# ScalarE issues the row copies of q's and k's high parts in both layers' first halves

**Profiler page.** The page is one execution under the profiler, slowest core; times in us unless marked ns, Lnnn a source line. Parts: engine busy times, 40 slices in busy tenths (PEclk is TensorE's granted clock), DMA queues, the critical chain, the costliest instruction groups (busy, mean ns, idle before and its releaser), DMA issues.

```text
span 180.3 us, 4241 instructions; the slowest of 8 cores (178.4 to 180.3 us)
## 1 busy us (share of the span) xinstructions
PE 167.3 (93%) x1477; PEld 140.7 (78%) x1477; DVE 144.4 (80%) x326; ACT 110.8 (61%) x213; POOL 95.5 (53%) x136
## 2 busy tenths in 40 slices
PE   5878797999999999999799899999998999999992
PEld 1356686767876679786499799999897989898992
DVE  6998989798999978669999899996374674289782
ACT  5867644877888687977364553265633546654860
POOL 6679794657699757989997965063000011002000
PEclk9999999999999999999999999999999999999999
DMA  6813544574602000900001006607552000000011
GB/s 143 254 68 102 153 122 144 138 157 141 221 1 80 5 0 12 340 1 4 0 4 59 0 4 167 182 2 175 133 151 75 3 5 1 5 0 0 4 58 58
DMA packets 11860, 14.30 MB, mean 79 GB/s; under 512 B 1280, under 2 KB 10688, under 8 KB 11840
## 3 DMA queue, kind: packets, MB, share of 16 engines
q1 hardware_dynamic: 8960, 8.20, 16.4%
q10 hardware_dynamic: 1824, 3.48, 7.1%
q0 software_dynamic: 1056, 2.36, 4.4%
HBM read 7.15 MB, written 0.52 MB: 43 GB/s over the span
## 4 chain that ended last, share of the span: by engine, by line
PE 67%; DVE 10%; POOL 9%; DMA 5%; issue 4%; SPq 2%; ACT 1%; DVEq 0%; POOLq 0%; ACTq 0%
PE ps L923 8%; PE ps L1015 6%; PE ps L889 6%; PE ps L970 6%; DMA rows<-qk 5%; PE ps L850 5%; PE ps L898 4%; PE ps L858 3%; PE ps L853 3%; PE ps L894 3%; PE ps L1028 3%; PE ps L817 2%; POOL ln_rs L710 2%; PE ps L903 2%; PE ps L981 2%
## 5 line engine op out<-in xcount | busy, mean ns | idle before, releaser
L1335 DVE TENSOR_REDUCE negm<-ps 128x4 f32<-128x768 f32 (+4 forms) x40 | 39.5, 1001 | 6.6 <-PE ps L858 3.5
L1108 ACT ACTIVATE work<-ps 128x1024 f32<-128x1024 f32 (+3 forms) x40 | 32.3, 832 | 10.8 <-PE ps L898 6.8
L710 POOL TENSOR_TENSOR ln_rs<-ln_ve,neg_half 128x1 f32<-128x1 f32 x16 | 10.0, 625 | 45.9 <-DVE ln_ve L1221 45.6
L597 POOL TENSOR_TENSOR work<-work,q_neg 128x768 f32<-128x768 f32 (+4 forms) x18 | 17.8, 992 | 12.6 <-DVE work L594 11.5
L1038 ACT ACTIVATE work<-ps 128x256 f32<-128x256 f32 (+3 forms) x34 | 14.4, 435 | 10.2 <-PE ps L923 5.7
L587 POOL TENSOR_TENSOR work<-work,q_maxima 128x768 f32<-128x768 f32 (+4 forms) x18 | 17.8, 991 | 0.0
L850 PE MATMUL ps<-rows 127*128 127x128 f32 (+3 forms) x64 | 16.1, 362 | 1.7 <-DMA rows<-qk 1.7
L923 PE MATMUL ps<-work 128*32 128x256 f32 (+3 forms) x352 | 17.0, 321 | 0.0
L889 PE MATMUL ps<-rows 128*128 128x256 f32 (+1 forms) x96 | 15.9, 292 | 0.0
L781 PE MATMUL ps<-identb 128*128 128x512 bf16 x47 | 13.2, 431 | 2.2 <-POOLq L665 2.2
L591 DVE SCALAR_TENSOR_TENSOR work<-work 128x768 f32<-128x768 f32 (+4 forms) x18 | 13.1, 730 | 2.3 <-ACT work L1172 1.1
(11 more groups left out here) (153 smaller groups left out, 488.4 us busy)
## 6 DMA issues: line engine op xcount, KB each, us to landing
rows<-qk SPq DMA_DIRECT2D x48, 128.0 KB, 2.6
w_first<-in_w_gu POOLq DMA_DIRECT2D x1, 1536.0 KB, 8.2
work<-in_w_att ACTq DMA_DIRECT2D x2, 512.0 KB, 5.1
work<-in_w_qkv ACTq DMA_DIRECT2D x2, 384.0 KB, 5.3
work<-in_w_gu SPq DMA_DIRECT2D x2, 384.0 KB, 5.0
w_gu_h<-in_w_dn POOLq DMA_DIRECT2D x1, 768.0 KB, 6.1
work<-in_w_dn ACTq DMA_DIRECT2D x2, 352.0 KB, 4.5
work<-in_x SPq DMA_DIRECT2D x2, 256.0 KB, 4.1
```

What stands on the lines that cost most here:

```text
L597: return eng.tensor_tensor(blocks(dst), blocks(xn), per_block(q_neg[w], xn.shape[-1] // BLK), ALU.mult)
L710: pool.tensor_tensor(ln_rs[w][:, t:t + 1], ln_ve[w][:, t:t + 1], neg_half[:, :], ALU.pow)\
L1108: act.activation(dst, head_columns(s, n, heads)[:, :, skip:n], ACT.Exp, scale=HD ** -0.5)\
L1335: dve.tensor_reduce(dst, src, AX_X, ALU.max, negate=True).then_inc(sems["max_done"], 1)
```

**Old kernel.**

| | before |
|---|---|
| median of 3 runs (range) | 181.46 us (181.15 to 181.99) |
| profiled execution: time / span | 182.12 us / 180.3 us |
| spans of the 8 cores | 178.4 to 180.3 us |
| granted TensorE clock | 0.998 to 1.000 of full speed |
| TensorE busy | 167.3 us (93%) |
| VectorE busy | 144.4 us (80%) |
| ScalarE busy | 110.8 us (61%) |
| GpSimd busy | 95.5 us (53%) |
| share of the last chain: PE, DVE, POOL, DMA | 67%, 10%, 9%, 5% |
| row copies | 48 issues by SyncE, 128 KB each, median 2.6 us to landing |

**Reference program.**

```python
x = x + attn0(layernorm(x))    # q, k, v = x @ w_qkv.T; softmax(q k^T / 4, causal) v
x = x + ffn0(layernorm(x))     # fp4(silu(fp4(x) Wg) * (fp4(x) Wu)) Wd, all fp4 in blocks of 16
x = x + attn1(layernorm(x))    # the same with biases, allowed = (j <= i) & (i - j < 64), then Wo
x = x + ffn1(layernorm(x))     # silu(x Wg) * (x Wu) @ Wd, weights integer / 127
```

**Change tried.** In attention 0 and 2 the copy of pass 0 (high q, high k) of each group becomes a step `rowsh` of ScalarE, issued into ScalarE's own queue right behind the step that writes the chunk's high parts; it counts on semaphores of its own. SyncE issues the two copies with low parts in one step. Attention 1 and 3 stay as they are.

```diff
     "ACT":
-... qpad.1.1 qk.0.0 kpad.1.0 wq.0.4 v.0 qk.0.1 tpa.1.1 tpa.1.0 tp.1.1 tp.1.0 ...
+... qpad.1.1 qk.0.0 rowsh.0.0 rowsh.0.1 kpad.1.0 wq.0.4 v.0 qk.0.1 rowsh.0.2 rowsh.0.3 tpa.1.1 tpa.1.0 tp.1.1 tp.1.0 ...
-... hq.2.1.4 u.2.3 qk.2.0 hT.2.0 qk.2.1 hT.2.1 hq.2.2.4 hq.2.3.4 ...
+... hq.2.1.4 u.2.3 qk.2.0 rowsh.2.0 rowsh.2.1 hT.2.0 qk.2.1 rowsh.2.2 rowsh.2.3 hT.2.1 hq.2.2.4 hq.2.3.4 ...
     "SP":
-xload.0 wload.0 xload.1 wload.1 rows.0.0 rows.0.1 rows.0.0 rows.0.1 rows.0.2 rows.0.2 rows.0.3 rows.0.3 negmax.0.0
+xload.0 wload.0 xload.1 wload.1 rows.0.0 rows.0.1 rows.0.2 rows.0.3 negmax.0.0
-... rows.2.0 rows.2.0 rows.2.1 rows.2.1 rows.2.3 rows.2.3 rows.2.2 rows.2.2 negmax.2.0
+... rows.2.0 rows.2.1 rows.2.3 rows.2.2 negmax.2.0
...
@@ -314,7 +315,8 @@
         "act1": {"act_ready": 1},
         "wth": {"wt_hi": 1},
         "tpa": {"x_shifted": 1},
-        "rows": {f"rows_in{step[2] if kind == 'rows' else 0}": 48},
+        "rows": {f"rows_in{step[2] if kind == 'rows' else 0}": 48 if i % 2 else 32},
+        "rowsh": {f"rows_high{step[2] if kind == 'rowsh' else 0}": 16},
         "tp": {"xT_ps": 1, "xT_hi": 1, split_of(min(i, 3)): 1, **({"xT_aff": 1} if i == 0 else {})},
         "max": {"scores": 1, "max_done": 1},
         "negmax": {"nm_ps": 1, "nm_round": 1, f"nm_in{par}": 16},
@@ -353,7 +355,7 @@
            "xTF_ps", "gu_ps", "hT_ps", "dn_ps", "dc_done", "wt_ps"],
     "ACT": ["nm_round", "w0_hi", "xT_hi", "qk_hi", "v_ready", "exps", "oT_ready", "oT_hi", "xTF_hi", "tanh_ready", "hT_hi", "h1_hi",
+            ... "rows_high0", "rows_high1", "rows_high2", "rows_high3", ...
     "DVE": ["v_biased", "g_ready", "h1_ready", "stats", "mean", "moments", "statsF", "meanF", "momentsF", "sums_in", "w_zeroed", "xh_ready", "xhF_ready", "xT_ready", "qk_ready", "max_done",
             "o_ready", "oT_split", "x_wo", "qx_max", "qx_floor", "qx1", "qx_sum", "qx3", "qh_max", "qh_floor", "qh1", "qh_sum",
             "qh3", "xTF_ready", "act_ready", "hT_ready", "x_ffn", "wq_max", "wq_floor", "wq1", "wq_sum", "wq3", "w0_lo", "k_padded0", "xT_aff", "xT_first", "v_padded"],
@@ -625,7 +627,7 @@
                     else:
                         sp.wait_ge(*at(f"k_padded{i}", ("kpad", i, c)))
                         sp.wait_ge(*at(f"q_padded{i}", ("qpad", i, c)))
-                    for n in (1, 2) if step in begun else (0,):
+                    for n in (1, 2) if step in begun or i % 2 == 0 else (0,):
                         of_q, of_k = PASSES[n]
                         sp.wait_ge(*at("qk_ready" if of_q or of_k else "qk_hi", ("qk", i, c)))
                         dst = rows[c][n:KX:KX // HD, heads, :, s * HS:(s + 1) * HS].rearrange("d h w n -> d (h w) n")
@@ -840,6 +842,8 @@
                     if k == 0:
                         pe.wait_ge(*at("masks_ready", ("masks", 2 * a)))
                         pe.wait_ge(*at(f"rows_in{g}", ("rows", i, g)))
+                        if half == 0:
+                            pe.wait_ge(*at(f"rows_high{g}", ("rowsh", i, g)))
                     n = job_columns(i, step)[0]
                     cols = head_columns(s, n, len(heads))
                     q, keys = q_rows[half][g // 2][:, heads_of(g), :], k_rows[g // 2][:, heads_of(g), :]
@@ -1065,6 +1069,18 @@
                     else:
                         act.wait_ge(*at("xT_ps", step))
                         copy(xT[0][:, :, of], by_chunk(s)[:, :, of]).then_inc(sems["xT_hi"], 1)
+                elif kind == "rowsh":
+                    g = step[2]
+                    c = g // 2
+                    if a == 0:
+                        act.wait_ge(*at("k_padded0", ("kpad", 0, c)))
+                        act.wait_ge(*at("q_padded0", ("qpad", 0, c)))
+                    else:
+                        act.wait_ge(*at("exp_scores", ("exp", 1, g, len(exp_jobs(1)) - 1)))
+                    act.wait_ge(*at("qk_hi", ("qk", i, c)))
+                    dst = rows[c][0:KX:KX // HD, heads_of(g), :, 0:HS].rearrange("d h w n -> d (h w) n")
+                    src = qk[c][g % 2 * GH * HD:(g % 2 + 1) * GH * HD, 0:3:2, :]
+                    act.dma_start(dst.bitcast(F32), src.bitcast(F32)).then_inc(sems[f"rows_high{g}"], 16)
                 elif kind == "tpa":
                     of, bank = slice(step[2] * P, (step[2] + 1) * P), pr.bank["tp", i, step[2]]
                     act.wait_ge(prep_affine, 16)
@@ -1080,6 +1096,8 @@
                     c = step[2]
                     for g in (2 * c, 2 * c + 1):
                         act.wait_ge(*at(f"rows_in{g}", ("rows", i - 1, g)))
+                        if i % 2:
+                            act.wait_ge(*at(f"rows_high{g}", ("rowsh", i - 1, g)))
                     if a == 0:
                         ins = copy(qk[c][:, 0:3:2, :], by_chunk(s))
                     else:
```

More of the change, by code:

```diff
@@ L157 @@
     "ACT": """
[L158 to L172, removed]
+kpad.1.1 w0.0 qpad.1.0 w0.1 tp.0.0 tp.0.1 qpad.1.1 qk.0.0 rowsh.0.0 rowsh.0.1 kpad.1.0 wq.0.4 v.0 qk.0.1 rowsh.0.2
@@ new lines @@
+rowsh.0.3 tpa.1.1 tpa.1.0 tp.1.1 tp.1.0 wt.0.0 wt.0.1 wload.2 negmax.0.0 wth.0.0 negmax.0.1 wq.1.4 qk.1.0 negmax.0.2
+wth.0.1 qk.1.1 exp.0.0.0 exp.0.0.1 wt.1.0 exp.0.1.0 wth.1.0 wq.2.4 pv.0.0.1 wt.1.1 wload.3 exp.0.2.0 exp.0.1.1 wth.1.1
+bload.0 pv.0.1.1 negmax.0.3 exp.0.2.1 wt.2.0 negmax.1.0 bload.1 wload.4 wth.2.0 wq.3.4 pv.0.2.1 wt.2.1 exp.0.3.0
+wth.2.1 exp.0.3.1 bsplit.0 bsplit.1 v.1 pv.0.3.1 wt.3.0 wth.3.0 negmax.1.1 exp.1.0.0 exp.1.0.2 exp.1.0.1 wt.3.1
+wload.5 exp.1.0.3 wq.4.4 negmax.1.2 exp.1.1.0 wth.3.1 exp.1.1.1 pv.1.0.3 exp.1.1.2 exp.1.1.3 wt.4.0 xq.1.0.4 exp.1.2.0
@@ new lines @@
+exp.1.2.2 pv.1.1.3 wth.4.0 tpF.1.0 negmax.1.3 wq.5.4 exp.1.2.1 exp.1.2.3 xq.1.1.4 u.1.0 u.1.1 exp.1.3.0 pv.1.2.3
+exp.1.3.1 exp.1.3.2 exp.1.3.3 tpF.1.1 hq.1.0.4 pv.1.3.3 wt.4.1 wth.4.1 hq.1.1.4 wt.5.0 u.1.2 wth.5.0 wt.5.1 u.1.3
+hT.1.0 wth.5.1 xq.2.0.4 hT.1.1 tpF.2.0 hq.1.2.4 hq.1.3.4 xq.2.1.4 u.2.0 hT.1.2 u.2.1 hT.1.3 tpF.2.1 biases.0 hq.2.0.4
+u.2.2 tp.2.0 tp.2.1 hq.2.1.4 u.2.3 qk.2.0 rowsh.2.0 rowsh.2.1 hT.2.0 qk.2.1 rowsh.2.2 rowsh.2.3 hT.2.1 hq.2.2.4
+hq.2.3.4 hT.2.2 hT.2.3 negmax.2.0 negmax.2.1 exp.2.0.0 exp.2.0.1 tp.3.0 tp.3.1 exp.2.1.0 negmax.2.2 qk.3.0 exp.2.1.1
@@ L173 @@
+negmax.2.3 qk.3.1 pv.2.0.1 exp.2.2.0 pv.2.1.1 exp.2.2.1 exp.2.3.0 pv.2.2.1 negmax.3.0 exp.2.3.1 pv.2.3.1 negmax.3.1
+exp.3.0.0 tpO.2.0 tpO.2.1 exp.3.0.1 negmax.3.2 pv.3.0.3 exp.3.1.0 negmax.3.3 exp.3.1.1 tpF.3.0 pv.3.1.3 exp.3.2.0
+exp.3.2.1 exp.3.3.0 exp.3.3.1 tpF.3.1 pv.3.2.3 pv.3.3.3 c.3.0 tpO.3.0 c.3.1 tpO.3.1 h1.3.0 c.3.2 h1.3.1 c.3.3 c.3.4
+h1.3.2 tpF.4.0 tpF.4.1 h1.3.3 c.3.5 h1.3.4 c.4.0 c.4.1 h1.3.5 h1.4.0 c.4.2 h1.4.1 c.4.3 h1.4.2 c.4.4 h1.4.3 c.4.5
+h1.4.4 h1.4.5
 """,
@@ L208 @@
     "SP": """
-xload.0 wload.0 xload.1 wload.1 rows.0.0 rows.0.1 rows.0.0 rows.0.1 rows.0.2 rows.0.2 rows.0.3 rows.0.3 negmax.0.0
+xload.0 wload.0 xload.1 wload.1 rows.0.0 rows.0.1 rows.0.2 rows.0.3 negmax.0.0
 negmax.0.1 rows.1.0 rows.1.0 rows.1.1 rows.1.3 negmax.0.2 rows.1.2 rows.1.1 rows.1.2 negmax.0.3 rows.1.3 negmax.1.0
-negmax.1.1 negmax.1.2 negmax.1.3 rows.2.0 rows.2.0 rows.2.1 rows.2.1 rows.2.3 rows.2.3 rows.2.2 rows.2.2 negmax.2.0
+negmax.1.1 negmax.1.2 negmax.1.3 rows.2.0 rows.2.1 rows.2.3 rows.2.2 negmax.2.0
 negmax.2.1 negmax.2.2 rows.3.0 rows.3.0 rows.3.1 rows.3.3 negmax.2.3 rows.3.1 rows.3.2 rows.3.3 rows.3.2 negmax.3.0
@@ L355 @@
     "ACT": ["nm_round", "w0_hi", "xT_hi", "qk_hi", "v_ready", "exps", "oT_ready", "oT_hi", "xTF_hi", "tanh_ready", "hT_hi", "h1_hi",
-            "wt_raw", "wt_hi", "wq_unit", "qx_unit", "qh_unit", "x_shifted", "b_hi", "k_padded1", "q_padded1", "w_loaded0", "w_loaded1", "b_loaded0", "b_loaded1", "biases_in"],
+            "wt_raw", "wt_hi", "wq_unit", "qx_unit", "qh_unit", "x_shifted", "b_hi", "k_padded1", "q_padded1", "rows_high0", "rows_high1", "rows_high2", "rows_high3", "w_loaded0", "w_loaded1", "b_loaded0", "b_loaded1", "biases_in"],
     "DVE": ["v_biased", "g_ready", "h1_ready", "stats", "mean", "moments", "statsF", "meanF", "momentsF", "sums_in", "w_zeroed", "xh_ready", "xhF_ready", "xT_ready", "qk_ready", "max_done",
```

**Predicted.** The chain of waits was taken as mostly TensorE from layer 0's second half on, with others waiting for ScalarE in layer 1's first half. 181.46 - 0.6 (layer 0) + 1.3 (layer 1) gave about 182.1 us, range 180.7 to 183.3.

**Outcome.** The edit cost 1.4% of the run time.

| | before | with the change |
|---|---|---|
| median (range, 5 runs each) | 181.46 us (181.15 to 182.0) | 183.51 us (182.84 to 185.36) |
| ratio, 95% interval | | 1.0136 (1.007 to 1.0201) |
| profiled execution: time / slowest span | 182.12 / 180.3 us | 183.46 / 181.7 us |
| median span of the 8 cores in it | 179.0 us | 180.55 us |
| from q's and k's first high parts in layer 1 to the end, median of 8 cores | 74.25 us | 75.65 us |

In some executions the cores of a die show a granted clock near 0.85 and take about 9% longer; the times of these executions and the spans of these cores are left out of every number here.

The account below looks back on a forecast made before the run.

Parts of the forecast that it names:

- Layer 0 gains 0.6 us, as TensorE's wait of 1.19 us for the last rows vanishes: Layer 0, first half: the 1.19 us wait, ended by a slow copy, should vanish; half counted because VectorE is nearly full, -0.6 us.
- SyncE would be through two to three microseconds earlier: Layer 0, first half: with four of its twelve copies moved, SyncE ends its issues two to three microseconds earlier.
- ScalarE's delay of 1.2 us in layer 0 is taken up by idle time: Before ScalarE's weight step: two issues cost 1.2 us; 0.89 us idle takes most, TensorE's next wait the 0.3 us left.
- Layer 1 loses 1.3 us by ScalarE's blocked order: Layer 1, first half: two issues per chunk delay hidden by 1.3 and 2.1 us, TensorE 1.0 to 1.6; counted +1.3 us.
- Little stands against it in layer 1: Layer 1, first half: TensorE's wait for rows is only 0.15 us, and low parts can't leave sooner, waiting for VectorE.

**Why the prediction was wrong.**

The kernel went from 181.46 to 183.51 us where 182.1 (180.7 to 183.3) was forecast. **The main cause of the loss: in layer 1's first half ScalarE issues two DMAs behind each q and k copy, and its next instruction, the hidden step that VectorE and then TensorE wait for, has to stand behind them.** The issues take 0.56 to 0.97 us each, 2.7 us together on the slowest core, and TensorE stands still 1.00 to 1.59 us for hidden on all eight cores, where it did not wait before. With the change in layer 1 alone the kernel was 1.27% (2.3 us) slower by the ratio, and the mean of its cores at full clock (0.996 or more) 1.5 us. With four 2 KB copies in the same places and no row copy moved, the stretch from layer 1's first q and k copy to the end was as long (76.2 us against 76.3, and 74.0 to 74.3 where layer 1 is unchanged).

The sum of the forecast was -0.6 us for layer 0 and +1.3 us for layer 1.

- *Layer 0 gains 0.6 us, as TensorE's wait of 1.19 us for the last rows vanishes.* **This is the step that failed.** In the whole change layer 1's first q and k copy starts 0.15 us later than before, not 0.6 earlier (medians of 8 cores). With layer 0's part alone the mean of the cores at full clock is 0.2 us higher (180.0 against 179.8 us), and in the whole change the latest core starts that copy at 105.85 us, against 105.93 before. The wait of 1.19 us stood in one of the eight cores, the slowest, whose profile was the one read. It came from a single copy that took 5.93 us to land. The time with layer 0's part alone, 0.9967 of before or -0.6 us by the ratio, looks like a hit, but it is partly luck. It is the tail that became shorter, not the work of TensorE. By the means of the times it is 0.4 us, and half of that goes with three of nine executions of the kernel before, in which the slowest core had a lower clock (0.989 to 0.991).
- *SyncE would be through two to three microseconds earlier.* Wrong on nearly all cores. SyncE ended its series between 23.1 and 25.1 us before (median of 8 cores 23.4) and ends it between 22.9 and 24.7 after (median 23.2). Its last four issues carry VectorE's low parts of the second q and k copy, and that copy itself came 0.56 us later, behind ScalarE's two issues.
- *ScalarE's delay of 1.2 us in layer 0 is taken up by idle time.* Half right. TensorE's next wait for ScalarE grew from 0.60 to 1.16 us, but most cores that start on time had their first exponential scores at 29.8 us before and after. On the two cores whose first q and k came 0.5 us late they came at 31.0 us, against 30.1 on cores as late before, so there it was not absorbed.
- *Layer 1 loses 1.3 us by ScalarE's blocked order.* The mechanism was right link by link, and the size nearly so on a typical core: the stretch grew by 1.4 us in the whole change, and layer 1's part alone cost the cores 1.5 us. The delays were put too low. The second hidden step was put 2.1 us later and VectorE's part of it 1.7; measured from the first q and k copy they came 2.6 and 2.2 us later (medians of 8 cores). Hidden had started 0.11 us before the q and k copy's end, and with the issues between them it cannot: the first pair delays hidden by 1.55 us, 0.3 more than its issues take. On the slowest core the fourth issue took 0.97 us instead of 0.57, and the delays were 2.85 and 2.4 us.
- *Little stands against it in layer 1.* Right: TensorE's wait for rows there was 0.15 us on the slowest core, at most 0.34 on the others, and low parts could not leave sooner.

By the cores the parts give +0.2 + 1.5 = +1.7 us, and the whole change cost +1.6 us (180.8 against 179.2). The times say a little more, +2.05 us. Three of the five executions with the change took 182.84 to 183.51 us, 1.4 to 2.05 above the median before. The other two took 184.97 and 185.36 us, each by one slow core with a clock of 0.988 and 0.991 (183.1 and 183.6 us). No trace of these two is kept. In the traces with the four small copies, the granted clock fell from 1.00 to 0.50 right behind TensorE's wait for hidden on two of eight cores, and their stretches were 1.2 us longer. In the 16 core traces of the whole change and of layer 1 alone it did not fall, though the wait was as long. So this is a likely cause of the two slow cores, but not a shown one, and why the clock falls on some cores only stays open. The forecast had no term for it. Whether layer 0's part makes such falls rarer is open too. None of its 80 cores had a clock below 0.996, where 11 of 128 had before. In its traces TensorE never waits 1 us or more for rows in layer 0's first half, where 14 of 32 core traces with layer 0 unchanged have such a wait. But no trace of the kernel before shows a fall.

It is not settled either why layer 1's stretch is 0.7 us longer with layer 1's part alone than with both. With layer 1's part alone TensorE waits 0.52 to 0.85 us for rows on all eight cores, about 35 us after the first q and k copy. With both there is no such wait for rows. Why it comes is not known.

The Trainium skill, in "DMA: Bandwidth & Descriptors", section "Issuing engines are not separate DMA queues", says that starting DMAs from several engines saves only the time a sequencer needs to initiate them. The traces agree: the moved copies landed in 2.5 us against 2.6 before, so nothing but issue time could be saved, and the copies left with SyncE took 3.1 us on the slowest core. The same sentence calls that time usually small beside the DMA; here it was 0.57 us a copy, a fifth of the landing time, and it lay on the chain.

**What to carry to other kernels.**

Moving a DMA's issue to another engine takes at least half a microsecond of that engine's instruction stream, at the sizes measured here (2 and 128 KB). Ask what stands behind the issue in that engine's order and who waits for it. Put the issue behind the instruction that others wait for: with group 0's issue placed so, the two ran side by side, and 1.5 of 2.3 us came back. Check whether a wait in the profile of the slowest core stands in the other cores too, before counting on its removal. And when a gain of 0.3% is read from the slowest core's time, look at the spans and clocks of all cores: here the typical core had gained nothing.

**What was not expected of the hardware.**

- Four rows of 512 bytes cost ScalarE 588 to 1431 ns an issue on the slowest core (median 593), 128 KB cost it 557 to 973 ns (median 566): the issue time does not grow with the bytes.
- Single issues took up to 2305 ns on SyncE and 1431 ns on ScalarE. Every core had one issue of 1.19 us or more in the first pair of 2 KB copies; no reason for the long ones is visible.
- An issue of ScalarE overlaps an activation that was dispatched ahead of it: with the copy placed behind the hidden step, it started at 105.75 us while that step ran from 105.56 to 106.05, and q's and k's next copy was not late.
- In the kernel with the four small copies the granted clock fell from 1.00 to 0.50 right behind a TensorE wait of 1.2 to 1.5 us on three of eight cores. On the five others it did not, behind waits of 1.2 to 1.4 us.
